# Two instead of four staging buffers for the bf16 parts of queries and keys in a four-layer encoder kernel

## The diff under test

`parts` has two buffers of three pieces instead of four: the pieces of i = 2 and i = 3 use the buffers of i = 0 and i = 1. Before it writes the first piece of i = 2 or 3, ScalarE waits until the stores of i = 0 or 1 of the same block are done, and before i = 0 or 1 until those of i = 2 or 3 of the block before. `gelu` waits for the stores of i = 2 and 3 alone. The pieces take three eighths of `gT` instead of six; what stood in `gT[:, 3:6]` moves nowhere else.

```diff
--- before.py
+++ after.py
@@ -390,8 +390,8 @@
         spread = sb("spread", [P, 2 * P])
         ctxn = sb("ctxn", [P, ND, S])
 
-        parts = [gT[:, 0:6, :].rearrange("p n t -> p (n t)").bitcast(BF16)[:, 3 * S * i:3 * S * (i + 1)]
-                 .rearrange("p (n t) -> p n t", t=S) for i in range(4)]
+        parts = [gT[:, 0:3, :].rearrange("p n t -> p (n t)").bitcast(BF16)[:, 3 * S * i:3 * S * (i + 1)]
+                 .rearrange("p (n t) -> p n t", t=S) for i in range(2)]
         rest = [gT[:, 6 + i, :] for i in range(2)]
         aT = gT[0:A, 0, :]
         eT = sb("eT", [A + 1, S])
@@ -571,7 +571,7 @@
                 dram, n = (k_dram, PARTS_K) if is_k else (q_dram, PARTS_Q)
                 for j in range(n):
                     sp.dma_start(dram[hs, j].rearrange("h d t -> h (d t)"),
-                                 parts[i][:, j % 3, :]).then_inc(parts_out[i], 16)
+                                 parts[i % 2][:, j % 3, :]).then_inc(parts_out[i], 16)
 
             def bias_first():
                 sp.wait_ge(setup_v, SETUP_V)
@@ -796,19 +796,22 @@
                 a = ATT[s, l]
                 act.wait_ge(qk_psum, 4 * a + i + 1)
 
-                if a:
-                    act.wait_ge(parts_out[i], 16 * (PARTS_K if i % 2 else PARTS_Q) * a)
-                act.activation(parts[i][:, 0, :], dense_bank[QK_BANK[i]][:], ACT.Identity,
+                n = PARTS_K if i % 2 else PARTS_Q
+                if i >= 2:
+                    act.wait_ge(parts_out[i - 2], 16 * n * (a + 1))
+                elif a:
+                    act.wait_ge(parts_out[i + 2], 16 * n * a)
+                act.activation(parts[i % 2][:, 0, :], dense_bank[QK_BANK[i]][:], ACT.Identity,
                                bias=bqk[l][:, i:i + 1]).then_inc(hi_done, 1)
 
             def mid(s, l, i):
                 act.wait_ge(rest_done, 4 * ATT[s, l] + i + 1)
-                act.activation(parts[i][:, 1, :], rest[i % 2], ACT.Identity).then_inc(mid_done, 1)
+                act.activation(parts[i % 2][:, 1, :], rest[i % 2], ACT.Identity).then_inc(mid_done, 1)
 
             def gelu(s, f, j):
                 n = FFN[s, f]
                 if j == 0:
-                    for i in range(4):
+                    for i in (2, 3):
                         act.wait_ge(parts_out[i], 16 * (PARTS_K if i % 2 else PARTS_Q) * QKV_BEFORE[s, f])
                 if f == 1 and j == 0:
                     act.wait_ge(rows_in, 16 * ROW_LOADS * (s + 1))
@@ -1013,12 +1016,12 @@
 
                 v.wait_ge(hi_done, 4 * ATT[s, l] + i + 1)
                 v.scalar_tensor_tensor(out=rest[i % 2], in0=dense_bank[QK_BANK[i]][:], scalar=bqk[l][:, i:i + 1],
-                                       in1=parts[i][:, 0, :], op0=ALU.add, op1=ALU.subtract).then_inc(rest_done, 1)
+                                       in1=parts[i % 2][:, 0, :], op0=ALU.add, op1=ALU.subtract).then_inc(rest_done, 1)
 
             def lo(s, l, i):
 
                 v.wait_ge(mid_done, 4 * ATT[s, l] + i + 1)
-                v.tensor_tensor(parts[i][:, 2, :], rest[i % 2], parts[i][:, 1, :],
+                v.tensor_tensor(parts[i % 2][:, 2, :], rest[i % 2], parts[i % 2][:, 1, :],
                                 ALU.subtract).then_inc(lo_done, 1)
 
             def values_out(s, l, i):
```

## The program it belongs to

```python
# layer 0; layer 3 has the same form, with attention_bias and src_mask in place of the causal mask
Q = (h @ Wq + bq).reshape(B, T, N_HEADS, D_HEAD).transpose(0, 2, 1, 3)
K = (h @ Wk + bk).reshape(B, T, N_HEADS, D_HEAD).transpose(0, 2, 1, 3)
V = (h @ Wv + bv).reshape(B, T, N_HEADS, D_HEAD).transpose(0, 2, 1, 3)
scores = jnp.einsum('bhqd,bhkd->bhqk', Q, K) / np.sqrt(D_HEAD)
attn = jax.nn.softmax(scores, axis=-1)
ctx = jnp.einsum('bhqk,bhkd->bhqd', attn, V)
```

## Where the time went without the edit

| | before |
|---|---|
| median of three runs | 1194.52 us (1193.41 to 1196.49) |
| the profiled execution | 1193.41 us, span 1191.5 us |
| TensorE matmul busy | 987.8 us (83%) |
| VectorE busy | 735.1 us (62%) |
| ScalarE busy | 691.7 us (58%) |
| GpSimd busy | 447.7 us (38%) |
| chain that ended last | PE 44%, DVE 20%, ACT 11%, issue 9%, DMA 8%, POOL 5%, SPq 2% |
| mean granted TensorE clock | 0.961 |

### Profiler output for the unedited kernel

The page is one execution under the profiler, slowest core; times in us unless marked ns, Lnnn a source line. Parts: engine busy times, 40 slices in busy tenths (PEclk is TensorE's granted clock), DMA queues, the critical chain, the costliest instruction groups (busy, mean ns, idle before and its releaser), DMA issues.

```text
span 1191.5 us, 22171 instructions
## 1 busy us (share of the span) xinstructions
PE 987.8 (83%) x7620; PEld 653.0 (55%) x7620; DVE 735.1 (62%) x1965; ACT 691.7 (58%) x1603; POOL 447.7 (38%) x672
## 2 busy tenths in 40 slices
PE   5377889898898797888789898799789998689768
PEld 2144555556465365555555576456466575447545
DVE  4368774564837638866773557746874857564750
ACT  1256666473746554676556556675666667366732
POOL 8000020000100636646035003945779436685820
PEclk9589999999899998999999999999899999899989
DMA  7846512405012564575623227557483456944700
GB/s 207 217 122 183 101 37 74 105 1 142 1 37 63 142 160 145 165 196 172 160 86 95 60 89 172 181 161 200 149 217 126 137 170 182 238 146 132 240 1 18
DMA packets 118113, 155.83 MB, mean 131 GB/s; under 512 B 12716, under 2 KB 80684, under 8 KB 118004
## 3 DMA queue, kind: packets, MB, share of 16 engines
q1 hardware_dynamic: 111748, 146.26, 44.5%
q10 hardware_dynamic: 4256, 4.19, 1.4%
q0 software_dynamic: 2000, 3.97, 1.3%
HBM read 135.51 MB, written 18.88 MB: 130 GB/s over the span
## 4 chain that ended last, share of the span: by engine, by line
PE 44%; DVE 20%; ACT 11%; issue 9%; DMA 8%; POOL 5%; SPq 2%; ACTq 0%; DVEq 0%; POOLq 0%
PE bank L1241 14%; PE bank L1230 7%; PE bank L1315 6%; PE bank L1329 4%; POOL bias L739 4%; PE bank L1297 4%; DVE bias L1086 3%; DVE mrow L1080 3%; DMA bias<-in_fside_Bx16xSxS 3%; PE bank L1196 3%; DMA k_parts<-gT 2%; ACT gT L816 2%; SPq L573 2%; DMA ks<-k_parts 2%; ACT bias L768 2%
## 5 line engine op out<-in xcount | busy, mean ns | idle before, releaser
L739 POOL TENSOR_TENSOR bias<-bias,negmask 128x256 f32<-128x256 f32 x512 | 334.5, 684 | 277.3 <-DMA bias<-in_fside_Bx16xSxS 271.5
L768 ACT ACTIVATE bias<-bias,mrow 128x512 f32<-128x512 f32 x256 | 184.2, 720 | 204.2 <-DVE mrow L1086 202.9
L1086 DVE CUSTOM_DVE_ANT_0 bias<-bank,bias 128x512 f32<-128x512 f32 x256 | 175.1, 687 | 189.5 <-PE bank L1297 167.8
L765 ACT ACTIVATE prob<-bank,mrow 128x128 f32<-128x128 f32 (+3 forms) x256 | 135.0, 528 | 198.2 <-DVE mrow L1080 196.8
L1297 PE MATMUL bank<-ks,qs 128*128 128x512 bf16 (+3 forms) x512 | 179.5, 351 | 69.1 <-ACT prob L765 35.5
L1080 DVE TENSOR_REDUCE mrow<-bank 128x1 f32<-128x128 f32 (+3 forms) x256 | 124.4, 487 | 174.6 <-PE bank L1300 173.4
L1315 PE MATMUL bank<-ident,bias 128*128 128x128 f32 x1024 | 161.2, 281 | 55.8 <-ACT pT L776 44.4
L1230 PE MATMUL bank<-hT,w 128*128 128x512 f32 x384 | 184.1, 610 | 11.0 <-ACT gT L816 9.9
L1315 PEld LDWEIGHTS bank<-ident,bias 128*128 128x128 f32 x1024 | 123.2, 144 | 122.7 <-ACT bias L768 70.9
L1241 PE MATMUL bank<-w,gT 128*128 128x256 f32 x768 | 174.3, 381 | 0.0
L1241 PEld LDWEIGHTS bank<-w,gT 128*128 128x128 f32 x768 | 142.5, 190 | 20.2 <-issue 2.7
(11 more groups left out here) (152 smaller groups left out, 1129.8 us busy)
## 6 DMA issues: line engine op xcount, KB each, us to landing
bias<-in_fside_Bx16xSxS SPq DMA_DIRECT2D x128, 512.0 KB, 4.6
w<-in_L_cond_W SPq DMA_DIRECT2D x16, 1024.0 KB, 5.5
qs<-q_parts SPq DMA_DIRECT2D x30, 384.0 KB, 9.7
ks<-k_parts SPq DMA_DIRECT2D x30, 384.0 KB, 11.4
q_parts<-gT SPq DMA_DIRECT2D x80, 128.0 KB
k_parts<-gT SPq DMA_DIRECT2D x48, 128.0 KB
w<-in_L_cond_Wi SPq DMA_DIRECT2D x4, 1024.0 KB, 5.1
w<-in_L_cond_Wo SPq DMA_DIRECT2D x4, 1024.0 KB, 5.5
```

Source lines behind the costliest of these rows:

```text
L739: pool.tensor_tensor(b_n, b_n, negmask[:, t, keys], ALU.add).then_inc(masked, 1)
L765: act.activation(prob_of(U), score_bank[U % 2][:, 0:n], ACT.Exp, bias=mrow[:, U % ROW_RING:U % ROW_RING + 1], accum_out=rsum[:, U % ROW_RI ...
L768: act.activation(prob_of(U), prob_of(U), ACT.Exp, scale=-1.0, bias=mrow[:, U % ROW_RING:U % ROW_RING + 1], accum_out=rsum[:, U % ROW_RING: ...
L1086: v.tensor_tensor_reduce(out=prob_of(U), in0=score_bank[U % 2][:], in1=prob_of(U), scale=-1.0, scalar=3e38, op0=ALU.add, op1=ALU.min, accu ...
```

## Timing with the edit

The kernel now needs 0.82% more time.

| | before | after |
|---|---|---|
| median beside each other | 1196.8 us (10 runs, 1193.41 to 1205.7) | 1207.98 us (10 runs, 1200.83 to 1214.49) |
| ratio to before | | 1.0082, 95% interval 1.0057 to 1.0106 |
| the profiled execution | 1193.41 us, span 1191.5 us | 1206.81 us, span 1205.0 us |
| mean granted TensorE clock, profiled | 0.961 | 0.940 |

The account below looks back on a forecast made before the run. The prediction had TensorE busy 83% of the span. It took 18 us of new ScalarE stall, less 7 us taken up, leaving 11 us: 1205.5 us, range 1199 to 1215.

Parts of the forecast that it names:

- The size of the stall: New ScalarE waits at first pieces: 3.7 us in the last block, 4.5 in the sixth, 2 in each other five; 18 us.
- What is taken up: Ahead of ScalarE's exponentials: about 1 us of each stall, 7 us in all, absorbed as TensorE turns probabilities two units behind.
- Later stores: At the query/key blocks: later pieces mean later stores, so little of the five GELU waits, 14.4 us, comes back.
- The last block: Last query/key block: the fourth piece must start 3.7 us later, of which about 1 us is taken up.
- Little more comes back: Beyond the 7 us taken up, little is regained: five GELUs already wait 14.4 us for key stores, and stores come later.

## Looking back

### Why the prediction was right: ScalarE stands still at the first piece, and about 1 us per block is made up in the sum, though not in each block

**Main cause.** The first of the three bf16 pieces of each query/key result is written by ScalarE, which issues these first pieces and the attention's exponentials and copies in one order. With two buffers it must wait, at the third and fourth first piece of a block, until the stores of the block's first queries and keys have landed in DRAM. These waits are 19.4 us in seven blocks, and the kernel goes from 1196.8 to 1207.98 us. With four buffers kept and only these waits added, it goes from 1198.77 to 1209.36 us, a ratio of 1.0091 against the change's 1.0082. With four buffers, no new wait, and ScalarE held for 2.97 us in each of these blocks by an activation that nobody reads, the ratio is 1.0098.

**The size of the stall.** The prediction took it from the trace of the kernel before: how late SyncE issues the key stores, and how long it then waits for them itself, 4.4 and 3.7 us in two cases. It put 3.7 us on the last of the seven blocks, 4.5 us on the sixth and 2 us on each of the other five, 18 us. Measured were 3.08, 4.34 and 12.0 us, together 19.4 us. In the seven blocks the fourth first piece starts 3.7 to 5.2 us after SyncE's last key store was issued (170.58 to 174.43 us in the third block, 495.31 to 500.52 us in the fifth), the bound that the estimate rested on. The Trainium skill, page "DMA: Bandwidth & Descriptors", section "Anatomy of one DMA — SWDGE (gpsimd) path", puts a DMA's fixed cost, most of it the receipt of the write, at about 2.0 us. These stores go by SyncE and eight follow each other, and the traces show nearly twice that or more. An estimate from these starts: with stores landed 2.0 us after the last issue, most of these waits would not be there.

**What is taken up.** The prediction let about 1 us of each stall, 7 us in all, be absorbed, since TensorE turns probabilities two units behind (a unit is one head and 128 queries). In the sum over the seven blocks this came out:

| kernel | ScalarE held (us) | lost (us, medians) | held less lost, per block (mean of seven) |
|---|---|---|---|
| an unread activation, 1.47 us per block | 10.3 | 1.3 | 1.3 |
| the new waits with four buffers | 17.1 | 10.6 | 0.9 |
| the wait for the key stores alone | 19.4 | 9.2 | 1.5 |
| the change | 19.4 | 11.2 | 1.2 |
| an unread activation, 2.97 us per block | 20.8 | 11.3 | 1.4 |

Each loss is uncertain by 3 to 4 us, so the last column by about 0.5 us, and what a lower TensorE clock adds is in it. Going from 1.47 to 2.97 us per block adds 10.5 us of hold and costs 9.9 us. A fixed share of each held microsecond fits worse: it would make the shorter hold's ratio 1.0047, half of the longer hold's loss, where 1.0013 (0.9986 to 1.004) was measured. It is unlikely and not ruled out: the longer hold's own interval starts at a ratio of 1.0065, and half of that loss, 1.0032, would fit.

Block by block, in the profiled executions, it is not the first microsecond of each stall. In the third block, with waits of 3.42 us, the exponentials fall 3.5 us further behind, from 1.2 us ahead of the kernel before to 2.3 us behind; in the sixth, with 4.34 us, 3.8 us. The second block gives all of its 2.81 us back, and so in the end do the seventh (1.28 us; 14.0 us behind ahead of it, 13.7 us after) and the last (3.08 us). With ScalarE held by the unread activation, 2.97 us in the third block gives 3.7 us of lag there and 1.47 us gives 0.6 us. So some blocks pass a long stall whole and others pass none, and that the rest is near 7 us in all is in part luck. What gives the time back in the second and seventh blocks is not shown.

A wait for the query stores alone, 5.7 us in four blocks, moved nothing that can be measured (ratio 0.9999, 0.9965 to 1.0033).

**Later stores.** The prediction expected that later pieces mean later stores, and that the GELU and the reload of the queries and keys give little back. The stores of the second pair do come later, by 11.3 us in all against those of the first pair. With ScalarE held for 2.97 us per block and no DMA waited for, the loss is the same 11.3 us, but there the stores come later too, by 15.5 us in all, so these runs do not tell the two apart. What speaks against the stores is the waits of those who use them, which did not grow: the GELU's went from 14.4 to 12.4 us, and TensorE's for the reloaded keys from

```profile
PE bank L1297 <- DMA ks<-k_parts: 25.6, 3, 18.3
```

to

```profile
PE bank L1300 <- DMA ks<-k_parts: 21.0, 2, 18.8
```

Nor is it VectorE, standing still for late first pieces: it waits 21.4 us for them before and 32.5 us after the change, but only 21.7 us with ScalarE held behind them. What is left is ScalarE withheld from the exponentials and copies, as TensorE's gap in the third block shows it: 0.48 us before, 3.57 us after the change, 3.35 us with ScalarE held for 2.97 us, each time ended by ScalarE's copy.

**Where the account was too simple.** Beside the uneven take-up two things went otherwise, and in part cancel in the sum.

The last block lost nothing, where the prediction charged it 2.7 us. Its exponentials ran 18.0 us late against 14.3 us ahead of it, and 70 us later 11.9 us. Before, TensorE waited there for the reload of the keys:

```profile
1017.10 0.61 PE L1297 MATMUL bank<-ks,qs 128*128 128x512 bf16 x1 [7.15 <-DMA ks<-k_parts]
```

and after, that wait has shrunk to

```profile
1030.09 0.61 PE L1300 MATMUL bank<-ks,qs 128*128 128x512 bf16 x1 [2.17 <-DMA ks<-k_parts]
```

so that 5.0 us come back. "Little more comes back" failed here. In the three other kernels that lost 9 us or more, the lag over this block changed by -1.7 to +0.3 us.

The other way went TensorE's clock, which the prediction left out. The same piece of work far from any new wait, from one exponential to the same later one (window and its length in us, then busy time and count of PE, PEld, DVE, ACT, POOL, granted clock, DMA share, GB/s), in the kernel before:

```profile
365.57:377.60 12.03, 10.02 (x76) 6.67 (x77) 8.13 (x27) 6.94 (x23) 0.00 (x0) 1.00 0.09 11
```

and after the change:

```profile
369.25:384.23 14.98, 14.01 (x75) 9.54 (x76) 8.22 (x27) 6.94 (x23) 0.00 (x0) 0.66 0.10 10
```

ScalarE's busy time is equal to the hundredth, TensorE's rises by 4.0 us, the stretch by 2.95 us, and the granted clock is 0.66. With the new waits alone it took 14.39 us at 0.76, with ScalarE held for 2.97 us per block 14.46 us at 0.76, with the key wait alone 14.49 us at 0.76, and in the two kernels whose loss lies within the noise, the query wait alone and the hold of 1.47 us per block, 12.03 and 12.02 us at 1.00. Over all their executions the mean granted clock was 0.9455 after the change (25 runs), 0.9447 with the waits alone, 0.9457 with the long hold and 0.9481 with the key wait alone, against 0.9504 (25 runs) and 0.9521 (23 runs) of the kernel before, beside the experiments, and 0.9516 and 0.9531 for the two kernels whose loss lies within the noise. A drop of 0.005 is 12 us more at the lower level in 1200 us; as such a stretch loses at most half its length, an estimate from these rows is up to 6 us of the 11. How much the clock really contributes was not isolated: no run held it fixed, and a lower clock may follow from the lost time as well as add to it. The Trainium skill, page "TensorE: Matmul & The Clock Gate", section "What's actually happening", says that the throttled state is the default and activity releases it; the stretch behind the third block's gap agrees, with the lower level granted after 3.9 us in which TensorE was busy for 0.33 us. For the stretch at 370 us, which has no new wait ahead of it, it stays open why it falls to the lower level in the shifted executions and not in the kernel before.

The two spans of the profiled executions differ by 13.5 us, more than the medians, since the profiled execution of before is one of its fastest.

### What to carry to other kernels

Before two stages share a staging buffer that a DMA empties, compare the issue of the last store plus its measured landing (here 3.7 to 5.2 us) with the time at which the next writer is due; the difference is a wait. If the writer's engine issues other work in the same order, that work waits too, and the price is the waits less what the consumers make up. Here that was 0.9 to 1.5 us per block as a mean, but anything from nothing to a whole wait in a single block: short waits can be free (1.47 us per block, 1.3 us lost) where longer ones are not (2.97 us per block, 11.3 us lost). Test it by holding that engine with work that nobody reads: it shows the price without a wait. Then look at what else the hold delays; here the stores came later as well.

### What the runs showed of the hardware

A key store issued behind five query stores by SyncE had landed, to the waiting engine, 3.7 to 5.2 us after its issue in all seven blocks of the kernel after. A loss of a few microseconds in one place went with a TensorE clock at the lower level in other places, as far as 196 us behind the wait ahead of it: 2.95 us more for a stretch of 12.03 us whose work is unchanged.
